# A new merge order of two streams on five engines, new bank loans, and no constant matmuls

## The chip, the cores and the metric

The kernel runs on one core of a Trainium2 chip. A core has a matmul engine (TensorE, PE in the profile, its weight loads PEld), a vector engine (VectorE, DVE), an engine for activation functions (ScalarE, ACT), a general engine (GpSimd, POOL) and an engine that here issues the transfers between memories (SyncE, SP). Each executes its own list of instructions in order; they wait for each other at semaphores. Matmuls write to PSUM, which the kernel uses as eight banks of 512 numbers in each of 128 partitions; operands lie in SBUF. The metric is the device time of one execution in microseconds, and less is better.

## The reference

Eight sequences of 256 tokens with 128 features go through two layers. Cut to what matters:

```python
x = L0_attn_x                                   # (8, 256, 128)
h = layernorm(x) * (1 + ca) + sa
x = x + ga * L0_attn(h)     # 96 keys a query: 64 local, 32 taken by top_k of an index score
h = layernorm(x) * (1 + cb) + sb
x = x + gb * L0_ffn(h)      # 2 x (attention in windows of 64, then a gated MLP)
h = layernorm(x) * (1 + ca1) + sa1
x = x + ga1 * L1_attn(h)    # 16 heads of 8 features, all keys
h = layernorm(x) * (1 + cb1) + sb1
x = x + gb1 * L1_ffn(h)     # 16 experts, 8 chosen per token, and a shared one
```

In `L0_attn` the chosen keys differ from query to query: `idx = top_k(I)`, then `key_c = (c_kv @ W_uk)[bi, idx]`, and likewise for the values. That is the gather of which the text speaks.

## The kernel before

The eight batches run as two streams: stream 0 has batches 0, 2, 4 and 6 with the tile `arena0` and PSUM banks 0 to 3, stream 1 the odd batches with `arena1` and banks 4 to 7. A third stream computes the experts of each batch in the tile `late` and borrows banks of either stream. For every engine a Python generator per stream (`tensor_stream`, `scalar_stream`, `sync_stream` and so on) emits the stream's instructions and yields between steps. The order of the work on an engine is a table written out: `STEPS_IN_TURN` holds, for each engine, pairs of a stream and a number of steps, and `turns(engine)` says whose generator goes next. So the order inside a stream is fixed, and the table alone decides how the streams are merged. All waits are on semaphores with constants; a step that is queued early on an engine holds back what stands behind it until its operands are there.

`LENT` gives for each batch and each of 18 loans the bank that the experts borrow. `BUSY` has for each stream a list of numbers, one for each call of `keep_busy`: so many constant matmuls (`still`, part of the tile `mean_mat`) are queued there, into a bank that the next real matmul overwrites. Their result is never read.

Steps that the text names, with the line in the profile of before:

- Layer normalisation: L597 (subtract the mean by a matmul), ScalarE's square L1269, L604 (variance), ScalarE's L1275 and L1279, VectorE's L1675 and L1678.
- Index scores and choice: VectorE's L1865, L1878, L1882, L1886, and the cast of the chosen indices L1888. SP saves them (L513, L515) and spreads them to all partitions (L524, tile `idxb`); VectorE makes one-hot matrices of them (L1899, L1907, L1908), TensorE gathers with these (L623, L631), VectorE takes the result out (L1920).
- Scores of the gathered keys: L647; SP stores them (L531) and returns them in another shape (L537).
- Attention of the first layer: scores L672, rows normalised by VectorE's L1690, L1695 and L1702, turned by L686 and L692, values L713 and L732.
- Window attention: qkv L805 and L811, turns L819 and L828, scores L747, values L763; its output L1048, and the MLP L1064, L1072, L1083.
- Last attention: L1102, scores L1122 and L1161, VectorE's reduction L2059, values L1141. Experts: L1217, L1226, L1236.

The index save and spread of a stream wait for its L1888 and for the other stream's last gather. ScalarE's functions need tables; a load is put in (L1253, L1255) whenever the next function needs another table than the last one on the engine, so the number of loads depends on the merge.

Of the kernel before, what the change touches and what calls it, by code (L numbers as in the profile page):

```python
# [49 lines left out]
def shape_constants():  # L50
# [44 lines left out]


STEPS_IN_TURN = {
    "pe": ("09120211021204110311031208120a12031203130319091304130212021408130413011303190216031a091408110c130c1408150613021a"
            "0317021a04150518041203160212081307120a140515081902180617021a0115021202180416021202110112021202140214021102120112"
            "0112031201120211011102120211012301110222122202110224012101221122112712022102221103210211011203211106210211011202"  # L100
            "110311012203210322031221061222132116211207142102120a110421012101210222160213211321130212011702140212051505140313"
            "071205110b1101120814061102140113021h021a041505180412051608120c1305120514021208110611021101120217021f041502150215"
            "0112021802180213021202140114011102120112011203120512220121022102210111022111210112241124112412211121022111021121"
            "1203110321021101120312021303211107220321031203211223021321130416021205132102211109120124130421012101210222110213"
            "21132113021601130214051607110311071305110514051102110612081502140115021k0115011604110518041603120a1307110a150715"
            "08140613021a0317021a04150212021801160212021302120214021401110112021201120112031302110312211101210221112302211221"
            "1124032201240222112111210212210611210511210112022212211203112111072203210321031222122102211321130715041421130212"
            "02110713012113211322130421011601210221051704120516081407140a110611011208140611021401150218021h031501120218011601"
            "12031102120d1107110a1405130212081406150218031c021a04120418011602120213021202140214021102120112011203120413231127"
            "122111231124122111231121132n"),  # L110
    "act": ("0d1207120513071c051704130412061402110c14081402130213031803130111021202140212041206120712011307180319021302120313"
            "04180812021204110312051201130214081802120219011402170212031304150512021e0f14031302110313012202120311231103130923"
            "072312231303210221162111211121051b041604220321130512231404110i21022103211402130114211301120413041302160513011505"
            "120a150318021904160112041808120212041106120712011302140512031202160212021201160212021602120313021g0312011303120h"
            "2105210121012104140413071122022113231322112113051221142115051h041221032101211303120523150i1302231102210221032103"
            "1721130312041302110216031203130515051205120213031e021602150115031201130812011108120312021303140a1902110114021602"
            "120313041802120313021g04120e140213031121011202110323120211031123120811042302210321120221132111211205132211211g04"
            "1204220321130312022303150914081422132102150521081402120414051201140214031208120213031802160215031603120118021201"
            "110112081202130b1302110614021402120117021502130313041502120313021f041103120g13211123132314221221112111211322152e"),
    "dve": ("0z0t1409110418041903160118041c071301160214051304110514051404160414011804160415021301110211081307110e140519011805"  # L120
            "17011704140213091503110515081106140412031904130115011e051701150411021504110414041204130411021i052c0323011104210e"
            "2101220d21011102220521012102241203110227032303220121130421110421041r061g2204220515061303211421142202140321051403"
            "21012204211607211422150214011502150314041105130e110514011c051c011704140213091503110c1508110616051401160513011b04"
            "140219031101150311051504110414021i0112011203122b032101210b2106210q24052711211122031307230123132511031a011f041d06"
            "1522062113031221041321142105170511221304110123032101220421140612012114221502190115021107120211031109130511061e05"
            "1g011c06150c1105150711091405120112031701110117051701170414021803110515041104140412021m052b0323012105240j2207220c"
            "1122112208130422042b13032111211a011b041e061822042202150722132214011406142103140516211422140311211301162104220a15"
            "0514041107130c110514011c0516011d0314011302150411061509110c140412031605140117051901150417021503110515041104140412"
            "021g01120114032p11221122132t"),
    "pool": ("0g1g01110h1h0i1i041405220a291b0114250211250f1h0i1i04140d2102291e0111250211250f1h0i1i0414210f291f0123112301210121"  # L130
            "0922061h0i1i04142k"),
    "sp": ("07130216011102220511011721031121041101110116210111022104110111011623"),
}
BUSY = [("e0h4fu00000002000000001000000000c000000001000002200000b000004004020300000100000000000000008000000002000000000000"
         "0202000020040b30066500001000000000000000000000000000000013050000060050000000050000200000000040000010000000000510"
         "0010000000030000004002600800004040000441"),
        ("0a0000g000d00000011000000003405000000000004052000200004000004001000700000000000000100000000000e07330050593002000"
         "2010010300005500000010000000000000000400000040070000000000a0000010007000060800001a000000000000001063010000090000"
         "0200000030000100000103000002000000440a48")]
LENT = ("2302746017403740433723475337266453365645012330121032342475370170565763313302107474015377743132475607130167760102"  # L140
        "01230123201112010201232013120301")


def turns(engine):
# [196 lines left out]
def program(nc, A, out, idx_scratch, score_scratch):  # L341
    ctx = ExitStack()
    with ctx:
# [145 lines left out]
        def lent(b, n):  # L489
            return int(LENT[LOANS * b + n])  # L490

# [87 lines left out]
        def tensor_stream(pe, s):  # L579
# [4 lines left out]

            busy = iter(BUSY[s])

# [1844 lines left out]
```

How the kernel before makes its waits and increments, by code:

```python
    def claim(self, pe, bank, *emptied):  # L195
        if bank in self.returned:
            pe.wait_ge(*self.returned.pop(bank))
        self.emptied[bank] = emptied
# [1 line left out]
    def borrow(self, pe, bank, returned):  # L200
        for wait in self.emptied.pop(bank, ()):
            pe.wait_ge(*wait)
        if bank in self.returned:
            pe.wait_ge(*self.returned.pop(bank))
        self.returned[bank] = returned
# [39 lines left out]
    def wait(self, n=None):  # L245
        self.eng.wait_ge(self.sem, self.n if n is None else n)
# [256 lines left out]
        def sync_stream(sp, s):  # L503
            m = mem[s]
            of = Signals(sig, s)
            at = of.at
            for r in range(ROUNDS):
                b = NS * r + s
                of.r = r
                yield
                sp.wait_ge(*at("top_ready", 1))
                first = LW * RANKS
                sp.dma_start(idx_scratch[s, 0:first].rearrange("(p r) -> p r", r=RANKS), m.topb[LW:P, 0, :])\
                  .then_inc(sig(f"idx_saved{s}"), 16)
                sp.dma_start(idx_scratch[s, first:].rearrange("(p r) -> p r", r=RANKS), m.topb[:, 1, :])\
                  .then_inc(sig(f"idx_saved{s}"), 16)
                yield
                last = before_in_gather(s, r)
                if last is not None:
                    sp.wait_ge(*Signals(sig, last[0]).at("gather_mm", 12, last[1]))
                sp.wait_ge(*at("idx_saved", 32))
                for n in range(3):
                    part = slice(LW * RANKS * n, LW * RANKS * n + LW * RANKS)
```

## Time and profile before

| | |
|---|---|
| median of 3 runs | 1375.53 us (1375.47 to 1381.08) |
| span of the profiled execution | 1374.3 us |
| TensorE busy | 1190.0 us, 87% |
| VectorE busy | 904.1 us, 66% |
| ScalarE busy | 879.0 us, 64% |
| GpSimd busy | 365.7 us, 27% |
| constant matmuls (L590) | 528, 81.2 us busy |
| mean granted clock of TensorE | 0.979 |

Busy time of an engine is the union of its instructions' spans. The granted clock is the share of TensorE's full clock that the chip let through: 1.00 is 2.4 GHz, 0.50 is 1.2 GHz, and a mean between them is a mixture in time. The chain of waits is followed back from the last instruction: at each step to what released it, or to the instruction before it on its engine. Idle time before an instruction is given with the instruction that ended it.

### The profile page before, as it was taken

The page shows a single profiled execution, that of the slowest core. Times are in us where ns is not written, and L with a number is a line of the kernel's source. Part 1 is how long each engine was busy: PE and PEld are TensorE (multiplying, and loading weights), DVE is VectorE, ACT ScalarE, POOL GpSimd, SP SyncE. Part 2 cuts the span into 40 slices and gives each one's busy share as a digit, 9 for nine tenths or more (in the row PEclk, how much of TensorE's full clock was granted, in tenths as well). Part 3 has the DMA queues.
Part 4 walks back from the last instruction along what each step waited for, and adds up shares of the span by engine and source line. Part 5 has one row for each costly group of instructions (what it writes and reads, how often), then busy time and mean ns, then how long its engine had stood idle before and what let it go on. Part 6 is the DMA issues. An engine that isn't in the chain of part 4 may idle for free.

```text
span 1374.3 us, 29830 instructions
## 1 busy us (share of the span) xinstructions
PE 1190.0 (87%) x11362; PEld 834.1 (61%) x11362; DVE 904.1 (66%) x2920; ACT 879.0 (64%) x2273; POOL 365.7 (27%) x580
## 2 busy tenths in 40 slices
PE   7879888968999878987999988987989988887897
PEld 6546555645766556655666755565666665555576
DVE  3866877564675867665677577766477686676534
ACT  3435777647575668854866587764667577784473
POOL 0530333101440422210531132321064042221012
PEclk9899999999999999999999999999999999999999
DMA  8121000000120100000102000000012100000000
GB/s 307 52 74 29 2 1 1 1 5 5 51 76 12 24 1 1 1 1 5 51 23 68 21 6 1 1 1 1 9 52 76 25 12 2 1 1 1 1 1 8
DMA packets 31790, 34.82 MB, mean 25 GB/s; under 512 B 19168, under 2 KB 23712, under 8 KB 31136
## 3 DMA queue, kind: packets, MB, share of 16 engines
q1 hardware_dynamic: 31648, 32.92, 7.9%
q8 instruction: 90, 1.47, 0.5%
q14 instruction: 52, 0.43, 0.1%
HBM read 25.46 MB, written 7.44 MB: 24 GB/s over the span
## 4 chain that ended last, share of the span: by engine, by line
PE 43%; DVE 22%; ACT 19%; DMA 4%; issue 4%; POOL 2%; SPq 2%; POOLq 0%; DVEq 0%; ACTq 0%
ACT arena L1523 5%; ACT arena L1264 4%; DVE small L2059 3%; PE ps L623 3%; DMA idxb<-idx_scratch 3%; PE ps L1226 3%; PE ps L1217 2%; PE ps L805 2%; PE ps L1122 2%; PE ps L1236 2%; PE ps L1141 2%; ACT L1253 2%; PE ps L763 2%; DVE arena L1865 2%; DVE arena L1707 2%
## 5 line engine op out<-in xcount | busy, mean ns | idle before, releaser
L1264 ACT ACTIVATE arena<-ps 128x512 f32<-128x512 f32 (+8 forms) x576 | 258.8, 471 | 191.9 <-PE ps L1141 24.0
L2241 POOL TENSOR_TENSOR arena<-arena 128x512 f32<-128x512 f32 x64 | 81.2, 1280 | 239.0 <-DVE arena L1732 237.7
L1523 ACT ACTIVATE arena<-arena,small 128x128 f32<-128x128 f32 (+1 forms) x256 | 130.0, 512 | 2.3 <-DVE small L1996 2.0
L1707 DVE CUSTOM_DVE_ANT_0 arena<-ps,mask_w_bf 128x128 f32<-128x128 f32 (+1 forms) x256 | 67.6, 320 | 57.0 <-PE ps L747 56.8
L2059 DVE TENSOR_REDUCE small<-ps 128x4 f32<-128x1024 f32 x64 | 75.5, 1219 | 27.2 <-PE ps L1122 26.8
L1576 ACT ACTIVATE arena<-ps 128x512 f32<-128x512 f32 x128 | 66.8, 604 | 33.6 <-PE ps L1161 33.5
L590 PE MATMUL ps<-mean_mat 128*128 128x256 bf16 x528 | 81.2, 287 | 6.3 <-ACT arena L1264 4.0
L686 PE MATMUL ps<-packed,arena 128*128 128x128 f32 x384 | 60.6, 281 | 23.2 <-DVE arena L1702 11.9
L1920 DVE TENSOR_TENSOR gath<-ps,rank_tab 96x512 f32<-96x512 f32 x96 | 62.8, 681 | 25.2 <-PE ps L623 12.6
L1470 ACT ACTIVATE arena<-arena,small 128x224 f32<-128x224 f32 (+1 forms) x128 | 56.7, 449 | 27.8 <-DVE small L1944 27.8
L1226 PEld LDWEIGHTS ps<-w_experts,late 128*128 128x128 f32 x544 | 66.9, 194 | 10.0 <-DVE late L2167 3.9
L1226 PE MATMUL ps<-w_experts,late 128*128 128x128 f32 x544 | 69.8, 280 | 2.7 <-DVE late L2167 2.3
L1695 DVE TENSOR_TENSOR arena<-arena,small 128x512 f32<-128x512 f32 x96 | 68.6, 715 | 3.1
L1217 PE MATMUL ps<-late,w_experts 128*128 128x256 f32 x256 | 67.9, 399 | 2.5 <-DVE late L2111 1.8
L590 PEld LDWEIGHTS ps<-mean_mat 128*128 128x128 bf16 x528 | 50.4, 102 | 31.4 <-issue 14.1
L1236 PE MATMUL ps<-late,w_experts 128*128 128x256 f32 x256 | 65.9, 388 | 2.7 <-DVE late L2111 1.8
L2111 DVE SCALAR_TENSOR_TENSOR late<-ps,late 128x128 f32<-128x128 f32 x128 | 39.7, 364 | 43.1 <-PE ps L1226 41.7
L686 PEld LDWEIGHTS ps<-packed,arena 128*128 128x128 f32 x384 | 42.8, 142 | 40.8 <-issue 26.2
L805 PE MATMUL ps<-w_wqkv,arena 128*128 128x512 f32 x128 | 62.0, 622 | 3.2 <-DVE arena L1685 3.0
L2330 POOL TENSOR_TENSOR late<-late 128x256 f32<-128x256 f32 x24 | 18.4, 766 | 162.3 <-ACT late L1644 162.3
L2218 POOL TENSOR_TENSOR arena<-arena 128x256 f32<-128x256 f32 x16 | 12.0, 752 | 185.3 <-ACT arena L1304 185.3
L623 PE MATMUL ps<-hot_ring,arena 128*96 128x512 bf16 x192 | 52.5, 409 | 9.5 <-DVE gath L1920 6.6
(296 smaller groups left out, 2972.5 us busy)
## 6 DMA issues: line engine op xcount, KB each, us to landing
idxb<-idx_scratch SPq DMA_DIRECT2D x24, 512.0 KB, 5.1
score_scratch<-arena SPq DMA_DIRECT2D x96, 64.0 KB, 1.7
w_experts<-in_experts SPq DMA_DIRECT2D x3, 1088.0 KB, 16.1
w_wqkv<-in_wqkv SPq DMA_DIRECT2D x1, 1536.0 KB, 8.1
arena<-score_scratch SPq DMA_DIRECT2D x96, 16.0 KB, 2.0
arena<-in_x SPq DMA_DIRECT2D x8, 128.0 KB, 2.2
out_x<-late SPq DMA_DIRECT2D x8, 128.0 KB, 1.8
packed<-in_packed SPq DMA_DIRECT2D x2, 503.0 KB, 4.0
```

The lines of the kernel that those rows point to most:

```text
L590: mm(to, still[:, 0:P], still, start=True, stop=True)
L623: last = mm(bank[g % 2][0:GF, :], m.kv_part[i][:, 0, :], hot[n][:, part], start=(i == 0), stop=(n < 2 and i == 2))
L686: last = pe.transpose(bank[2][:, cols(h)], probs[:, h, :], ident[:, :])
L805: mm(bank[2 * k + j], m.sh[:, cols(k)], wqkv[:, l, 512 * j:512 * j + 512], start=True, stop=True)\
L1217: last = mm(bank[:, L * h:L * h + L], experts[:, 0, 4 * i - 3 + 2 * j + h, :], late.hT, start=True, stop=True)
L1226: last = mm(ups[j][:, L * h + P * k:L * h + P * k + P], late.moe_h[:, first:first + P], experts[:, 2, e, :], start=True, stop=True)
L1236: last = mm(ups[j][:, L * h:L * h + L], experts[:, 1, 4 * i - 3 + 2 * j + h, :], late.hT, start=True, stop=True)
L1264: return act.activation(dst, src, ACT.Copy)
L1523: ins = act.activation(probs, probs, ACT.Exp, bias=nb[s][:, i, h:h + 1], scale=cqs[s][:, T, hh_:hh_ + 1], accum_out=ls[s][:, i, h:h + 1])
L1707: ins = dve.tensor_tensor_reduce(masked[:, h, 0:n], bank[h % 2][:, n * (h // 2):n * (h // 2) + n], mask, 1.0, least(h), ALU.add, ALU.max, ...
L2059: st.mark(dve.tensor_reduce(to, src, AX.X, ALU.max))
L2241: ins = pool.tensor_tensor(own, own, turned, ALU.add)
```

## The change

Three tables get new contents; nothing else is touched. The order inside each stream stays, and with it every computation; the merge on all five engines and the borrowed banks are new, and `BUSY` is zero throughout, so that no constant matmul is queued. The number of real instructions is the same on every engine but for two more table loads on ScalarE. The code grows by 13 lines, so line numbers behind the tables are 13 higher after the change.

```diff
 STEPS_IN_TURN = {
-    "pe": ("09120211021204110311031208120a12031203130319091304130212021408130413011303190216031a091408110c130c1408150613021a"
...
+    "pe": ("0111071202120812051208110312031103110811011101120113011103150314051606110111061603130113031301150114031502140212"
...
-    "sp": ("07130216011102220511011721031121041101110116210111022104110111011623"),
...
+    "sp": ("0311021204160211210121051201162103112103120316210311210512011623"),
...
 }
-BUSY = [("e0h4fu00000002000000001000000000c000000001000002200000b000004004020300000100000000000000008000000002000000000000"
...
-LENT = ("2302746017403740433723475337266453365645012330121032342475370170565763313302107474015377743132475607130167760102"
...
+BUSY = [("0000000000000000000000000000000000000000000000000000000000000000000000000000000000000000000000000000000000000000"
...
+LENT = ("2354650710272703346732456237266450366574016232102160732461730170646752323302135670612347746122473630170623733307"
...
```

SP, the first round, from the first return of batch 0's scores on. Before:

```order
L531 DMA score_scratch<-arena0 32x512 x4
L537 DMA arena0<-score_scratch 16x8x32 x4
L531 DMA score_scratch<-arena0 32x512 x4
L537 DMA arena0<-score_scratch 16x8x32 x4
L513 DMA idx_scratch<-arena1 64x32
L515 DMA idx_scratch<-arena1 128x32
L524 DMA idxb<-idx_scratch 128x2048 x3
```

and after:

```order
L544 DMA score_scratch<-arena0 32x512 x4
L550 DMA arena0<-score_scratch 16x8x32 x4
L526 DMA idx_scratch<-arena1 64x32
L528 DMA idx_scratch<-arena1 128x32
L537 DMA idxb<-idx_scratch 128x2048 x3
L544 DMA score_scratch<-arena0 32x512 x4
L550 DMA arena0<-score_scratch 16x8x32 x4
```

The save and the spread of batch 1's indices moved ahead of the second store and return of batch 0's scores.

VectorE, the third round, where the indices of batch 5 arrive while batch 4's rows are normalised (`small0` and `arena0` are batch 4's, `hot_ring` and `idxb` hold batch 5's). Before:

```order
L1899 TENSOR_SCALAR hot_ring<-idxb,packed 128x2048 x2
L1690 RECIPROCAL small0<-small0 128x4
L1695 TENSOR_TENSOR arena0<-arena0,small0 128x4x128
L1702 TENSOR_TENSOR arena0<-arena0,small0 128x4x32
L1907 TENSOR_SCALAR idxb<-idxb,packed 128x2048
```

and after:

```order
L1703 RECIPROCAL small0<-small0 128x4
L2180 TENSOR_TENSOR late<-late,ps 128x512
L1708 TENSOR_TENSOR arena0<-arena0,small0 128x4x128
L1715 TENSOR_TENSOR arena0<-arena0,small0 128x4x32
L1703 RECIPROCAL small0<-small0 128x4
L1912 TENSOR_SCALAR hot_ring<-idxb,packed 128x2048 x2
L1920 TENSOR_SCALAR idxb<-idxb,packed 128x2048
```

The reciprocal and the two multiplications of batch 4's first rows moved ahead of the one-hot matrices that wait for batch 5's indices.

TensorE, the second half of the first round's first window layer (`arena0` is batch 0's, `arena1` batch 1's). Before:

```order
L1048 MATMUL ps<-arena0,w_wo 128x256 x4
L763 MATMUL ps<-arena1 64x128 x4
L686 MATMUL ps<-packed,arena1 128x128 x4
L747 MATMUL ps<-arena1 128x192 x4
L590 MATMUL ps<-mean_mat 128x256 x11
L597 MATMUL ps<-arena0,center_mat 128x256
L763 MATMUL ps<-arena1 64x128 x4
L604 MATMUL ps<-arena0,mean_mat 128x256
L590 MATMUL ps<-mean_mat 128x256 x2
```

and after:

```order
L1061 MATMUL ps<-arena0,w_wo 128x256 x4
L699 MATMUL ps<-packed,arena1 128x128 x4
L760 MATMUL ps<-arena1 128x192 x4
L776 MATMUL ps<-arena1 64x128 x4
L610 MATMUL ps<-arena0,center_mat 128x256
L617 MATMUL ps<-arena0,mean_mat 128x256
L699 MATMUL ps<-packed,arena1 128x128 x4
```

The constants are gone, and batch 0's two normalisation matmuls stand next to each other, one turn and one score step of batch 1 earlier.

## Rows read from the trace of the kernel before

**Rows 1.** The page: span, busy time by engine, the chain by engine.
```profile
span 1374.3 us, 29830 instructions
...
PE 1190.0 (87%) x11362; PEld 834.1 (61%) x11362; DVE 904.1 (66%) x2920; ACT 879.0 (64%) x2273; POOL 365.7 (27%) x580
...
PE 43%; DVE 22%; ACT 19%; DMA 4%; issue 4%; POOL 2%; SPq 2%; POOLq 0%; DVEq 0%; ACTq 0%
```

**Rows 2.** Waits of TensorE: us in total, times, longest us.
```profile
PE ps L1122 <- DVE arena L2065: 21.3, 16, 1.9
...
PE ps L686 <- DVE arena L1702: 11.9, 11, 2.9
```

**Rows 3.** Groups by line: busy us, mean ns, idle us before them with releasers.
```profile
L590 PE MATMUL ps<-mean_mat 128*128 128x256 bf16 x528 | 81.2, 287 | 6.3 <-ACT arena L1264 4.0 <-ACT arena L1345 1.4 <-DVE arena L1717 0.7
...
L1255 ACT ACT_TABLE_LOAD x42 | 53.9, 1283 | 0.8
```

**Rows 4.** Chain in order of time: start us, us, what; first and last constants.
```profile
107.95 0.33 PE ps L590 x2
...
1336.50 0.87 PE ps L590 x8
```

**Rows 5.** Timeline at two runs of constants: start us, us, engine, line, operation.
```profile
246.30 0.29 DVE L1685 COPY arena<-arena 64x255 f32<-64x255 f32 x1
...
247.38 1.38 PE L590 MATMUL ps<-mean_mat 128*128 128x256 bf16 x11
248.60 0.60 PE L597 MATMUL ps<-arena,center_mat 128*128 128x256 f32 x2
...
590.54 0.41 DVE L1678 TENSOR_SCALAR arena<-arena,modT 128x256 f32<-128x256 f32 x1
...
591.01 1.35 PE L1102 MATMUL ps<-arena,packed 128*128 128x256 f32 x5
```

**Rows 6.** Clock: the core, a gap, two stretches (busy us by engine, granted clock, DMA).
```profile
core 0: 1374.3 us, clock 0.979
...
192.98 0.66 PE L763 MATMUL ps<-arena 128*64 128x128 f32 x8 [1.78 <-ACT arena L1264]
...
193.94:197.35 3.41, 3.41 (x5) 1.33 (x4) 1.35 (x3) 2.53 (x10) 0.56 (x1) 0.50 0.00 0
...
940.00:960.00 20.00, 13.68 (x177) 9.35 (x175) 11.11 (x18) 12.37 (x25) 2.09 (x2) 1.00 0.00 1
```

**Rows 7.** Timeline of SP and of L1888 where indices are saved and spread.
```profile
77.19 0.28 DVE L1888 CAST arena<-arena 128x64 bf16<-128x64 uint32 x1
...
77.93 2.46 SPq L537 DMA_DIRECT2D arena<-score_scratch  x4
80.44 0.60 SPq L513 DMA_DIRECT2D idx_scratch<-arena  x1
...
401.86 2.47 SPq L537 DMA_DIRECT2D arena<-score_scratch  x4
404.44 2.54 SPq L524 DMA_DIRECT2D idxb<-idx_scratch  x3
...
1053.36 0.48 SPq L513 DMA_DIRECT2D idx_scratch<-arena  x1
...
1054.51 1.85 SPq L531 DMA_DIRECT2D score_scratch<-arena  x4
```

**Rows 8.** Timeline of VectorE and TensorE where indices of another batch arrive.
```profile
407.74 0.66 PE L686 MATMUL ps<-packed,arena 128*128 128x128 f32 x4 [1.13 <-DVE arena L1702]
...
732.14 0.76 DVE L1899 TENSOR_SCALAR hot_ring<-idxb,packed 128x2048 bf16<-128x2048 bf16 x1 [2.29 <-DMA idxb<-idx_scratch]
...
735.18 0.29 DVE L1702 TENSOR_TENSOR arena<-arena,small 128x128 f32<-128x128 f32 x1
...
735.52 0.66 PE L686 MATMUL ps<-packed,arena 128*128 128x128 f32 x4 [2.88 <-DVE arena L1702]
...
1067.07 0.66 PE L686 MATMUL ps<-packed,arena 128*128 128x128 f32 x4 [2.91 <-DVE arena L1702]
```

More of the change, by code:

```diff
@@ L97 @@
 STEPS_IN_TURN = {
-    "pe": ("09120211021204110311031208120a12031203130319091304130212021408130413011303190216031a091408110c130c1408150613021a"
[L99 to L129, printed above, removed]
@@ L130 @@
-    "pool": ("0g1g01110h1h0i1i041405220a291b0114250211250f1h0i1i04140d2102291e0111250211250f1h0i1i0414210f291f0123112301210121"
-            "0922061h0i1i04142k"),
-    "sp": ("07130216011102220511011721031121041101110116210111022104110111011623"),
-}
-BUSY = [("e0h4fu00000002000000001000000000c000000001000002200000b000004004020300000100000000000000008000000002000000000000"
[L135 to L139, printed above, removed]
@@ new lines @@
+    "dve": ("110b110z0g120d110213021a021101130112021a011501120113011403110211021103110115031201150111031205120413041303110115"
+            "0118021303130111011102110111011101110111011708110811011105110112011105120111011202130111011703120218021503120314"
+            "061102140214041103110711061202120111011103190212031501140314021b01130118061302120513041101112104130411011i210625"
+            "02270621110721022101210721042107110222042202110225120111032206230122011221012202231202210613011b0213011101110121"
+            "120117211e011122012109110121120115011301211101210112031302140121041102120222110222041204112111011421022116021301"
+            "12011402140315071201110711051106140115011201110112021c0113011102130112021101140211051101140513071103120811041402"
+            "1305150214011103160115011101110111011101130215011101130216021105110113031204110112011i031403211226022604210d210l"
+            "22062503210123122101210111211102110424031323011122110121021221190312011101150216011201211801142113210921031b2111"
+            "0121130311011101110211021102110112210121022101122102220315220422051422011101120116011101110112011605140411071101"
+            "11051107120212011201170111021m0212021503150912061202110211061206130713011102140113011102110117031701110111031502"
+            "1901120412021202120311041402110211021m03210325012201250122012203210b210f2104210222110121061121112301122102210924"
+            "0121032112211125110211011101140213011501180212021301182112210116210221021105112101110211211622140112021201120313"
+            "041203130212221221112112011202122113011221110112031122091402110111051308120712041105110214011101150213021b021b03"
+            "13011302150211031101110312011106120e1101120211011103130416011101140113021101160116011101110313021101120215011405"
+            "120311051401110112031h01120112032q11211223122s"),
@@ new lines @@
+    "pool": ("02110511091d01120h19011808110913011e0211021221110522022106221125011701152112230226110g1h03110e1b0116021101130521"
+            "0222072714011a012311221121032201210d211f01130i1h0314032105210221052311241a011323112111220521012102210911011h0h12"
+            "211f031101132k"),
+    "sp": ("0311021204160211210121051201162103112103120316210311210512011623"),
+}
+BUSY = [("0000000000000000000000000000000000000000000000000000000000000000000000000000000000000000000000000000000000000000"
+         "0000000000000000000000000000000000000000000000000000000000000000000000000000000000000000000000000000000000000000"
+         "0000000000000000000000000000000000000000"),
+        ("0000000000000000000000000000000000000000000000000000000000000000000000000000000000000000000000000000000000000000"
+         "0000000000000000000000000000000000000000000000000000000000000000000000000000000000000000000000000000000000000000"
+         "0000000000000000000000000000000000000000")]
@@ L144, in turns @@
+LENT = ("2354650710272703346732456237266450366574016232102160732461730170646752323302135670612347746122473630170623733307"
+        "02310132203712471527355367250637")
 def turns(engine):
```

29 lines of the change are left out of this document (28 added, 1 removed).

## The prediction, made before the changed kernel had run

> **What bounds the kernel now.** I read the page first: what each engine is busy with, and the chain that ended last. TensorE is busy for 1190.0 of 1374.3 us, but it is only 43% of the chain; VectorE and ScalarE together have 41% [rows 1]. So no engine is simply full. The two batches in flight hand work from engine to engine, every engine takes it in a fixed order, and what counts is who stands in front of whom. Then I read the waits of TensorE by releaser. The largest is the last layer's scores waiting for VectorE's reductions (21.3 us), then the attention's turns waiting for VectorE's normalised rows (L686, 11.9 us in 11 waits, the longest 2.9 us) [rows 2]. Over the whole timeline of the engine, idle stretches of at least 0.15 us come to 173 us in 208 places, from 7.2 us at the start to 0.9 us near the end. Third, the groups by line: 528 constant matmuls (L590) are 81.2 us of TensorE's busy time [rows 3].
>
> The profiled execution's span is 1374.3 us; the median of the runs shown is 1375.5 us, 1.2 us more, and I add that to every sum by starting from 1375.5.
>
> **The constants left out.** A constant matmul is queued ahead of a real one that waits, so it costs time only when it is still running once the real one's operands are there. Counted back to back, the 110 runs of them take about 71 us. On the chain that ended last they make 27 pieces with 17.6 us in all; the first and the last are shown [rows 4]. That is the most that leaving them out can save in the old order. At the least it saves nothing: where eleven of them end, at 591.01, the next matmul starts at once, but VectorE's L1678 that it needs was done only at 590.95 [rows 5]. The opposite case stands there too: at 247.38 eleven constants hold back L597 until 248.60, though its last operand was ready at 246.59; all 1.2 us are lost [rows 5]. Comparing the end of the releaser with the start of the next matmul for each of the 27 pieces leaves about 11 us of true delay. I take **-11 us**, bounds 0 and -17.6. The new order for this second place also brings L597 and L604 together, so that L604's wait for ScalarE has no matmul to cover it; such a wait is paid in the gap term below.
>
> **The clock without them.** The mean granted clock is 0.979, so about 58 us of the span ran at the lower level of 1.2 GHz, in 12 stretches; one is 193.94 to 197.35, 3.41 us at 0.50 with TensorE busy throughout, just after an idle gap of 1.78 us in front of L763 [rows 6]. One such stretch costs at most half of its 3.41 us, 1.7 us. A gap alone does not decide it: 940 to 960 stayed at 1.00 with TensorE busy for only 13.68 of 20 us [rows 6]. In the timeline 34 idle gaps of at least 1.4 us stand against those 12 stretches, about one in three. Without the constants, 15 runs and their neighbouring idle join to gaps of that size; six lie in the first 85 us, where TensorE waits for the input, ScalarE, VectorE and POOL in any case, nine behind. One in three of nine is 3; with two for shorter gaps I count 5 new stretches, 8.5 us of TensorE time, and take **+6 us** of it on the chain, bounds 0 and +25 (all fifteen).
> The Trainium skill (TensorE: Matmul & The Clock Gate, section "Why this matters for your kernels") tells the reader to leave no idle gaps between bursts of matmuls because the clock then falls back. [...]
>
> **The new order on SP.** The second stream's gather waits for a chain of two transfers: its indices are saved, then spread to all partitions. In batch 1 the indices were ready at 77.47 (VectorE's L1888), but SP was still issuing another return of scores from 77.93 and issued the save at 80.44: 2.97 us late [rows 7]. The new order puts save and spread ahead of that return. In batch 3 the spread went out at 404.44, right behind a return of 2.47 us that began at 401.86 [rows 7]; the return now stands behind it, which gains between 0 and 2.5 us, as the saves had to land in that time too. I take 1. Batch 5 gains at most 0.9 us in the same way. In batch 7 the order goes against it: the save was issued at 1053.36, and one store of scores that ran from 1054.51 for 1.85 us [rows 7] now stands ahead; that costs up to 2.5 us. Sum **-3 us**, bounds 0 (the late returns then hold back the first stream's rows) and -5.
>
> **The new order on VectorE and TensorE.** Half of the real instructions on each engine stand where they stood (47% on TensorE, 54% on VectorE), and the pairing of stages is the same; nothing is redone at large. The moves that I can price best are on VectorE at the gathers. In batch 4, VectorE waited for the spread indices of the other stream until 732.14, ran L1899, and only then normalised stream 0's rows (L1690, L1695, L1702, done at 735.47); TensorE's L686 sat idle for 2.88 us until then [rows 8]. The new order puts the three ahead of L1899. It does so in batches 2 and 6 too, where L686 had waited 1.13 and 2.91 us [rows 8]. These three are 6.9 us. Elsewhere moves go both ways: of 217 places where TensorE idled or ran constants (228 us), the new order puts net work in front, up to the size of the gap, for 51 us, and takes it away for 33 us; at TensorE's 43% of the chain the difference of 18 is 8 us. These two ways of counting overlap, so I take **-9 us** in all, bounds +14 (33 at 43%, nothing won) and -22 (51 at 43%). The largest wait, L1122 behind VectorE's reductions [rows 2], has the same rows around it in both orders and stays.
>
> **Table loads and banks.** ScalarE loads its tables in whatever order the steps come: the new order needs 2 more loads at 1283 ns [rows 3], 2.6 us, of which I put **+1 us** on the chain; bounds 0 and +2.6. The new bank loans change which bank the experts' matmuls use, not their number; these lines waited little for a bank before, and I cost the loans at nothing. If that cover goes, an expert step waits for one eviction, and the page of the changed kernel would show L1217 or L1236 behind a releaser of the other stream.
>
> **Sum:** 1375.5 - 11 + 6 - 3 - 9 + 1 = 1359.5, so **1360 us**.
>
> **The rivals.**
> *Slower: the clock.* If all nine later gaps fall (9 x 1.7 = 15 us), half of the six early ones do too (5 us), the constants turn out mostly hidden (-5.5) and the moves win nothing, the sum is 1375.5 + 20 - 5.5 + 1 = 1391 us. For it: the fall after 1.78 us [rows 6]. Against it: as many gaps of that size without a fall, and the rows at 940 [rows 6]. With constants at -11 and no gain from the moves it ends above the old time by over 0.5% from 10 new stretches on the chain on. [...]
> *No change: hidden anyway.* The constants filled time in which nothing could run, the moves win at one place and lose at the next, and what ends last is a fixed round trip between engines: -3 (constants) - 3 (SP) + 4 (clock) + 1 gives 1374.5 us. For it: half of the instructions have not moved, and the largest wait is untouched. Against it: the 17.6 us on the chain.
> *Much faster: the moves carry over.* Every wait that VectorE's and SP's order made (18 us: 11.9 for L686 and some 6 for the spreads) goes, the constants give their full 17.6, and few stretches fall (+2): 1375.5 - 35 + 2 = 1342 us. Against it: what goes at one engine is usually late next at another by most of it.
> That the change doesn't do what it says is no rival here: not one constant is left in TensorE's order.
>
> **How the numbers follow.** The forecast (1352 to 1368) has a chance of 0.45, much faster 0.15, hidden anyway 0.23, slower by the clock 0.17. About 0.5%, 6.9 us, is what a measurement of this kernel can tell from no change; so faster (below 1368.6) is 0.45 and 0.15, **0.60**, same **0.23**, slower (above 1382.4) **0.17**. The range reaches into the rivals on both sides until about one in ten is left out at each end: **1340 to 1387 us**.
>
> **What would show it.** Right: L590 gone and TensorE idle longer than before in sum, while its real matmuls end earlier; about 17 stretches at the lower level and a mean clock near 0.97; in batch 1 the save of the indices issued within 1 us of L1888; L686 behind L1702 well under 11.9 us; 85 table loads on ScalarE's two lines where there were 83. Wrong: a mean clock below 0.955 would mean the clock rival; L1122, L763 and L604 growing by what the constants gave back would mean that they were hidden; a gain above 25 us would mean that the moves are worth more than the rows of single waits show.

## The result, and the profile after

The changed kernel takes 1408.13 us (median of 3 runs, 1403.38 to 1415.92): 1.0254 times the kernel before, 95% interval 1.0203 to 1.0305. The forecast was 1360 us with a range to 1387; the change made the kernel 2.5% slower. Lines of `after` are those of before plus 13. Its page (span, busy time by engine, the chain by engine):

```profile
span 1414.1 us, 28834 instructions
...
PE 1177.5 (83%) x10834; PEld 818.5 (58%) x10834; DVE 893.3 (63%) x2920; ACT 878.5 (62%) x2275; POOL 366.0 (26%) x580
...
PE 59%; ACT 17%; DVE 16%; issue 4%; POOL 3%; DMA 2%; SPq 1%; POOLq 0%; DVEq 0%; ACTq 0%
```

528 constants with 81.2 us [rows 3] went, yet TensorE is busy for only 12.5 us less, and its share of the chain rose from 43% [rows 1] to 59%. The real matmuls have become slower. The clock tells why. The core as a whole:

```profile
core 0: 1414.1 us, clock 0.947
```

and two stretches of it (length, busy us by engine, granted clock, DMA):

```profile
132.08:145.73 13.65, 13.13 (x53) 8.82 (x52) 5.68 (x23) 4.21 (x15) 0.00 (x0) 0.50 0.00 1
234.48:244.72 10.24, 8.92 (x13) 4.37 (x14) 5.49 (x15) 2.80 (x9) 1.31 (x2) 0.50 0.00 0
```

A mean clock of 0.947 over 1414.1 us means 2 x 0.053 x 1414.1 = 150 us at 1.2 GHz, against 58 us before (0.979 [rows 6]). These are single executions. The three of the changed kernel have clocks of 0.947 to 0.956, 140 us at 1.2 GHz in the mean; the 106 executions of the kernel before that were made beside the experiments have 0.960 to 0.986, 77 us in the mean. TensorE's timeline inside and ahead of these two stretches:

```profile
124.10 0.71 PE L685 MATMUL ps<-arena 64*128 64x128 f32 x8 [0.69 <-ACT arena L1277]
...
131.48 0.66 PE L699 MATMUL ps<-packed,arena 128*128 128x128 f32 x4 [0.65 <-DVE arena L1715]
132.18 1.22 PE L610 MATMUL ps<-arena,center_mat 128*128 128x256 f32 x2
...
137.19 1.12 PE L699 MATMUL ps<-packed,arena 128*128 128x128 f32 x4
...
229.33 1.46 PE L1085 MATMUL ps<-arena,w_w 128*128 128x256 f32 x6
...
234.51 2.93 PE L1096 MATMUL ps<-arena,w_w 128*128 128x256 f32 x6 [1.70 <-DVE arena L2040]
238.73 6.66 PE L818 MATMUL ps<-w_wqkv,arena 128*128 128x512 f32 x8 [1.29 <-DVE arena L1698]
```

Six matmuls of one shape take 1.46 us at the full clock (L1085) and 2.93 us at half of it (L1096). In the 8 us ahead of the stretch of 13.65 us no gap is longer than 0.69 us, and TensorE works in 13.13 of its 13.65 us. The waits of TensorE (us in total, times, longest us) and the table loads:

```profile
PE ps L699 <- DVE arena L1708: 14.7, 12, 2.1
PE ps L776 <- ACT arena L1277: 14.4, 17, 3.5
PE ps L855 <- POOL arena L2242: 14.0, 4, 7.1
PE ps L617 <- ACT arena L1282: 13.9, 22, 1.4
PE ps L1135 <- DVE arena L2078: 12.7, 12, 1.8
...
PE ps L699 <- DVE arena L1715: 5.8, 8, 1.8
...
PE ps L699 <- DVE arena L1711: 5.0, 7, 1.2
...
L1268 ACT ACT_TABLE_LOAD x43 | 55.2, 1283 | 0.8
L1266 ACT ACT_TABLE_LOAD x42 | 53.9, 1283 | 0.7
```

L1135, and L699 behind L1715, wait 12.7 and 5.8 us instead of 21.3 and 11.9 [rows 2]; L699 behind L1708 and L855 behind POOL wait 14.7 and 14.0 us instead of 4.3 and 4.8. The rows of before for these:

```profile
PE ps L686 <- DVE arena L1698: 6.0, 7, 2.2
...
PE ps L842 <- POOL arena L2229: 4.8, 3, 3.0
...
PE ps L686 <- DVE arena L1695: 4.3, 6, 1.8
```

The same three multiplications normalise the rows of both of the first layer's attentions. The last of them is L1715 (L1702 before) where gathered keys are attended, and L1708 or L1711 (L1695 or L1698 before) in the windows. So L699 waits less at the gathers, 5.8 us instead of 11.9, and more in the windows, 19.7 instead of 10.3: 25.5 us behind normalised rows in all, where it was 22.2. The timeline of ScalarE shows a wait that the prediction had nowhere, 6.84 us at L1353:

```profile
235.08 0.53 ACT L1536 ACTIVATE arena<-arena,small 128x192 f32<-128x192 f32 x1
235.52 0.18 ACT L1536 ACTIVATION_READ_ACCUMULATOR arena<-arena,small 128x1 f32 x1
242.55 0.60 ACT L1353 ACTIVATE arena<-ps 128x512 f32<-128x512 f32 x1 [6.84 <-PE ps L818]
...
248.04 0.54 ACT L1536 ACTIVATE arena<-arena,small 128x192 f32<-128x192 f32 x1
```

L1536 is the exponential of the window softmax (L1523 before). Batch 0's next four stand behind L1353, a square of batch 1's keys, which waits for L818, which is the slow one above. In the kernel before the eight exponentials run in one row with only two evictions among them, and the square (L1340) follows them. And SP, where batch 1's indices are saved:

```profile
83.57 0.23 DVE L1901 CAST arena<-arena 128x64 bf16<-128x64 uint32 x1
...
83.83 0.48 SPq L526 DMA_DIRECT2D idx_scratch<-arena  x1
```

The save goes out at once, 0.03 us after the cast has ended at 83.80, where it was 2.97 us late [rows 7]. But the cast itself ends 6.33 us later than before (77.47 [rows 7]), so the save still goes out later than the 80.44 of before.

### The profile page after: what moved, and what is told of

Same layout as the page of the kernel before. It is cut to its first block, busy times and chain, and to the rows that moved or that the text cites. A ratio compares the mean times of both kernels' runs of the same rounds, so it can differ in the third digit from the quotient of the medians.

```text
span 1414.1 us, 28834 instructions
## 1 busy us (share of the span) xinstructions
PE 1177.5 (83%) x10834; PEld 818.5 (58%) x10834; DVE 893.3 (63%) x2920; ACT 878.5 (62%) x2275; POOL 366.0 (26%) x580
## 4 chain that ended last, share of the span: by engine, by line
PE 59%; ACT 17%; DVE 16%; issue 4%; POOL 3%; DMA 2%; SPq 1%; POOLq 0%; DVEq 0%; ACTq 0%
ACT arena L1536 4%; ACT arena L1277 4%; PE ps L1230 4%; PE ps L636 4%; PE ps L1239 3%; PE ps L818 3%; PE ps L1249 3%; ACT arena L1589 3%; DVE small L2072 3%; PE ps L699 2%; DVE arena L1720 2%; PE ps L760 2%; PE ps L1174 2%; PE ps L776 2%; PE ps L1154 2%
## 5 line engine op out<-in xcount | busy, mean ns | idle before, releaser
L1277 ACT ACTIVATE arena<-ps 128x512 f32<-128x512 f32 (+7 forms) x576 | 257.8, 470 | 212.0 <-PE ps L784 23.3
L1536 ACT ACTIVATE arena<-arena,small 128x128 f32<-128x128 f32 (+1 forms) x256 | 129.6, 510 | 2.6 <-DVE small L2009 2.2
L699 PE MATMUL ps<-packed,arena 128*128 128x128 f32 x384 | 65.0, 295 | 27.7 <-DVE arena L1708 14.7
L699 PEld LDWEIGHTS ps<-packed,arena 128*128 128x128 f32 x384 | 46.0, 150 | 50.7 <-issue 29.8
L818 PE MATMUL ps<-w_wqkv,arena 128*128 128x512 f32 x128 | 66.7, 657 | 4.8 <-DVE arena L1698 3.2
L1708 DVE TENSOR_TENSOR arena<-arena,small 128x512 f32<-128x512 f32 x96 | 68.7, 715 | 2.7
L1282 ACT ACTIVATE arena<-ps 128x256 f32<-128x256 f32 x48 | 18.3, 382 | 74.6 <-PE ps L610 74.6
L2180 DVE TENSOR_TENSOR late<-late,ps 128x512 f32<-128x512 f32 x64 | 43.6, 683 | 32.7 <-PE ps L1249 32.4
L760 PE MATMUL ps<-arena 64*128 64x192 f32 (+1 forms) x512 | 56.4, 342 | 7.4 <-DVE small L2009 4.1
```

Source lines behind the costliest of these rows:

```text
L699: last = pe.transpose(bank[2][:, cols(h)], probs[:, h, :], ident[:, :])
L760: last = mm(bank[j][:, n * i:n * i + n], m.qT[rows_, 2 * half + i, cols(T)], m.kT[rows_, 2 * half + i, key_cols(T)], start=True, stop=True)
L818: mm(bank[2 * k + j], m.sh[:, cols(k)], wqkv[:, l, 512 * j:512 * j + 512], start=True, stop=True)\
L1277: return act.activation(dst, src, ACT.Copy)
L1536: ins = act.activation(probs, probs, ACT.Exp, bias=nb[s][:, i, h:h + 1], scale=cqs[s][:, T, hh_:hh_ + 1], accum_out=ls[s][:, i, h:h + 1])
```

## The experiments

The two theories after the result: **clock** (without constants TensorE falls to the lower clock more often, and that is the loss) and **merge** (the new order makes waits of its own). The tables can be exchanged in part: the steps of each stream are the same, and the two orders differ in some 200 to 250 groups of steps on each of TensorE, ScalarE and VectorE, with the same steps done between the groups, so that single groups can be put in the other order. The new loans were not tried apart from the new merge: they give banks back in an order that only it follows. All ratios are to runs of the kernel before on the same chip; "us" is the ratio less 1, times 1375.5. "Own constants" are constants placed anew where TensorE idles in that order. The clock is that of the one profiled execution; the executions of a run differ among themselves by up to 0.026.

| run | ratio (95%) | us | clock |
|---|---|---|---|
| changed kernel | 1.0254 (1.0203 to 1.0305) | +34.9 | 0.947 |
| e1 old merge, no constants | 1.0098 (1.0062 to 1.0134) | +13.5 | 0.954 |
| e2 new merge, old constants | 1.0244 (1.0211 to 1.0277) | +33.6 | 0.956 |
| e3 before, new SP | 0.9992 (0.9968 to 1.0016) | -1.1 | 0.979 |
| e4 changed, old SP | 1.0313 (1.0273 to 1.0353) | +43.1 | 0.945 |
| e5 new merge, own constants | 1.0089 (1.0055 to 1.0122) | +12.2 | 0.979 |
| e6 old merge, own constants | 0.9956 (0.9931 to 0.9980) | -6.1 | 0.974 |
| e7 changed, old POOL | 1.0302 (1.0264 to 1.0340) | +41.5 | 0.944 |
| e8 = e5, one stretch old | 1.0042 (1.0014 to 1.0070) | +5.8 | 0.985 |
| e9 = e5, 33 steps old | 1.0040 (1.0011 to 1.0069) | +5.5 | 0.979 |
| e10 = e6, new start and SP | 0.9938 (0.9915 to 0.9961) | -8.5 | 0.979 |
| e11 = e10, new VectorE, 3 places | 1.0014 (0.9993 to 1.0036) | +1.9 | 0.975 |
| e12 changed, 33 steps old | 1.0206 (1.0175 to 1.0236) | +28.3 | 0.953 |
| e13 = e8, old from 515 us on | 0.9983 (0.9952 to 1.0015) | -2.3 | 0.977 |
| e14 = e8, two more stretches old | 0.9970 (0.9939 to 1.0001) | -4.1 | 0.982 |
| e15 = e10, new VectorE, 2 places | 0.9974 (0.9942 to 1.0005) | -3.6 | 0.972 |

### Constants and clock: e1, e2, e5, e6

e1, the kernel before without its constants:

```diff
-BUSY = [("e0h4fu00000002000000001000000000c000000001000002200000b000004004020300000100000000000000008000000002000000000000"
+BUSY = [("0000000000000000000000000000000000000000000000000000000000000000000000000000000000000000000000000000000000000000"
...
```

> The old merge and the old bank loans, with every constant matmul left out; the constants' results are never read, so nothing of the computation is missing. Theory (clock): the constants held the clock, and leaving them out is what cost the 33 us. Then this kernel is as slow as the changed one, 1395 to 1415 us, with 22 or more stretches at 1.2 GHz (12 before, 28 in the changed kernel) and a mean granted clock of 0.945 to 0.96. Rival (merge): the constants were mostly a cost and the new order is what is slow; then this comes at 1360 to 1376 us, with a clock of 0.97 or more. Both in part: 1377 to 1394 us, and the new merge costs the rest.

e2, the changed kernel with that first table:

```diff
-BUSY = [("0000000000000000000000000000000000000000000000000000000000000000000000000000000000000000000000000000000000000000"
+BUSY = [("e0h4fu00000002000000001000000000c000000001000002200000b000004004020300000100000000000000008000000002000000000000"
...
```

> The new merge and the new loans, with the old numbers of constants at the same calls of each stream (528 in all; in the new order they stand at the same steps of their stream, but not always at an idle place of TensorE). Theory (clock): much of the loss comes back though the places were not chosen for this order: 1378 to 1392 us, fewer than 22 stretches, clock above 0.96. If the new order is better by itself as predicted (12 us for its moves), it can end at 1365 to 1378. Rival (merge): the constants only add work in front of real matmuls: 1403 to 1420 us.

e1 is 13.5 us slower than before, with 0.954: the case "both in part". So the constants are worth 13.5 us in the old order, net of what they cost. The 11 us that leaving them out was to save aren't seen: three waits that the prediction named as the sign of constants that were hidden grew by 11.9 us in sum. L1122 went from 21.3 [rows 2] to 22.4; the others in e1, and then in the kernel before:

```profile
PE ps L1122 <- DVE arena L2065: 22.4, 17, 1.9
PE ps L763 <- ACT arena L1264: 19.0, 15, 2.2
PE ps L604 <- ACT arena L1269: 14.9, 23, 1.2
...
PE ps L763 <- ACT arena L1264: 14.0, 15, 1.8
PE ps L604 <- ACT arena L1269: 9.1, 17, 1.1
```

e2 gains nothing; its time lies in the rival's range. The old numbers stand at the same steps of their streams, but TensorE no longer idles there: 64 of the 110 calls, with 235 of the 528 constants, stand where it idles less than 0.15 us in the changed kernel. The clock, 0.954 to 0.967 in its six executions, is hardly above the changed kernel's. That says nothing yet on the merge; for it both merges need constants at their own idle places:

```diff
-BUSY = [("0000000000000000000000000000000000000000000000000000000000000000000000000000000000000000000000000000000000000000"
+BUSY = [("l0f2yz000b000000000002000000000000300a04d0000c0000000402302055003040000000000000000000000a0000000068000036007000"
...
```

> The new merge and loans, with constants put where TensorE itself idles in the new order: at each call ahead of which the profile of the changed kernel shows a gap of at least 0.3 us, as many as fit into the gap less 0.2 us at 0.112 us each (928 in all, at 147 calls). Clock theory: the whole loss is the clock, the first runs of old constants in the new order only stood at the wrong places; then the clock comes back to 0.975 or more and the time to 1366 to 1382 us. Merge theory: taking the constants out of the old order cost 13 us (measured), the other 20 us are the new merge's own; then the clock comes back too, but the time stays at 1388 to 1400 us. Third case: constants at idle places do not hold the clock (below 0.965), and the time stays above 1400 us.

> The old merge and loans, with constants by the same rule from the profile of the old order without constants (828 in all, at 122 calls, instead of the 528 of before). Control for the run before it: both merges with constants by one rule. Expected by both theories: clock 0.975 or more, 1368 to 1382 us. What tells them apart is the difference of the two: under 8 us by the clock theory, 14 us or more by the merge theory.

e5 has its clock back (0.976 to 0.983; the kernel before beside it 0.964 to 0.981), and is 22.7 us faster than the changed kernel (34.9 - 12.2): that is the clock's part, net of what the constants cost, for 150 - 2 x 0.021 x 1390.2 = 92 us less at 1.2 GHz, about a quarter of a microsecond each. The 12.2 us that are left, and 18.3 us against e6 (intervals apart), are the own part of the merge and its loans. Both theories hold, and neither alone. e6 beats the kernel before by 0.44%.

The kernel before gives the same price without any change of its code. Over its 106 executions, a microsecond more at 1.2 GHz goes with 0.26 us more of time (0.20 to 0.31 in the five series; correlation 0.79). That shows that the two go together, not which comes first. By this price, an estimate, the 41 us more of e1 (119 against 78 in the mean) are about 11 of its 13.5 us, and the 63 us more of the changed kernel about 16 of its 34.9. e5 has 18 us less than the kernel before beside it, so at that kernel's clock the merge would cost nearer 17 us than 12.2, close to the 18.3 against e6.

### SyncE and POOL: e3, e4, e7

e3 puts the new order on SP into the kernel before, e4 the old one into the changed kernel, e7 the old order on POOL:

```diff
-    "sp": ("07130216011102220511011721031121041101110116210111022104110111011623"),
+    "sp": ("0311021204160211210121051201162103112103120316210311210512011623"),
```

> The kernel before, with only the order on SyncE of the changed kernel; four other engines, constants and loans as before. The prediction's term: -3 us (0 to -5), so 1371 to 1376 us, with batch 1's index save issued within 1 us of the cast of its indices. Rival: the late returns hold back the first stream's rows of gathered scores, and TensorE's matmuls behind them wait: 1376 to 1382 us.

> The changed kernel with the order of before on SyncE; no constants, new merge on the other four engines. If SyncE's new order gains its 3 us in the new merge, this is 3 us slower than the changed kernel: 1406 to 1411 us. If SyncE's order is part of the loss, it is faster than the changed kernel: 1395 to 1402 us. The clock theory expects no more than 3 us either way and a clock within 0.005 of the changed kernel's.

```diff
-    "pool": ("02110511091d01120h19011808110913011e0211021221110522022106221125011701152112230226110g1h03110e1b0116021101130521"
+    "pool": ("0g1g01110h1h0i1i041405220a291b0114250211250f1h0i1i04140d2102291e0111250211250f1h0i1i0414210f291f0123112301210121"
...
```

> The changed kernel with the order of before on POOL alone (no constants). In the changed kernel's profile TensorE waits 14.0 us in 4 places at L855 for POOL's L2242, the longest 7.1 us; if POOL's new order is what makes the merge slower, this comes at 1388 to 1398 us; if not, within 4 us of the changed kernel (1404 to 1412 us).

SP's order gains 1.1 us in the old merge (interval -4.4 to +2.2). In the new one the ratios say 8 us for SP's and 6.6 us for POOL's, with intervals that overlap the changed kernel's. The times of e4 and e7, 1421 and 1422 us, lie above every range that was set for them. Neither new order is the cause of the loss, as the kernel isn't faster with the old one in its place; the 7.1 us wait of L855 behind POOL is no loss that POOL's old order would mend.

### The place: e8, e9, e12

When each step ends in e5 is compared with the same step in e6. At 215 us e5 is 2 us ahead, at 270 us 8 us behind. e8 takes the old order in that stretch, e9 only the steps around the wait of 6.83 us; the streams of ScalarE's 13 steps in a row, and of TensorE's 5, 7 and 8:

```diff
-act 1 0 1 1 0 1 0 1 1 1 1 0 0
+act 0 0 0 0 0 1 1 1 1 1 1 1 1
-pe 0 0 1 1 1
+pe 1 1 1 0 0
...
-pe 1 0 1 1 1 0 0
+pe 0 0 0 1 1 1 1
...
-pe 0 0 0 0 0 0 0 1
+pe 1 0 0 0 0 0 0 0
```

> The kernel of the run with the new merge and its own constants (1390.8 us), with the old merge and the old merge's own constants in one stretch only: the second half of the first round's first window layer and what follows it (219 to 272 us; 28 groups of steps on TensorE, ScalarE, VectorE and POOL). Step by step, the new merge with own constants is 2 us ahead of the old one with own constants at 215 us and 8 us behind at 270 us. Theory (the merge loses 10 us in this stretch): 1379 to 1384 us. Rival (the loss there is made up later in any case, what ends last is elsewhere): 1387 to 1393 us.

> The same kernel (new merge, its own constants) with only 13 steps of ScalarE and 20 of TensorE in the old order: in the profile of the new merge ScalarE waits 6.83 us at L1353 (a square of batch 1's queries and keys, behind TensorE's L818) while four softmax activations (L1536) of batch 0 that are ready stand behind it; they run 9 us later than in the old merge. Theory (this one place makes most of the 10 us of that stretch): 1380 to 1385 us. Rival (the place was only where the lower clock of that stretch showed, or VectorE's order makes it): 1387 to 1393 us.

e9 gives all that e8 gives: 6.7 us by ratio, e8 6.4. The interval of each overlaps the end of e5's, so neither is certain alone; two kernels with the same step moved agree. Its timeline, ScalarE and TensorE:

```profile
226.00 1.56 PE L1096 MATMUL ps<-arena,w_w 128*128 128x256 f32 x6 [1.70 <-DVE arena L2040]
227.83 0.66 PE L776 MATMUL ps<-arena 128*64 128x128 f32 x8 [0.26 <-ACT arena L1277]
...
228.80 0.54 ACT L1536 ACTIVATE arena<-arena,small 128x192 f32<-128x192 f32 x1
...
228.85 3.70 PE L818 MATMUL ps<-w_wqkv,arena 128*128 128x512 f32 x8 [0.37 <-DVE arena L1698]
...
230.93 0.58 ACT L1353 ACTIVATE arena<-ps 128x512 f32<-128x512 f32 x1
```

and the stretch around it, columns as above:

```profile
224.00:240.00 16.00, 12.23 (x74) 7.46 (x72) 13.88 (x37) 11.94 (x31) 6.98 (x10) 1.00 0.00 0
```

The exponentials run ahead of the square, and ScalarE doesn't wait. L776 stands in what was a gap, and L818 takes 3.70 us instead of 6.66 at a clock of 1.00. So the place is order and clock at once: idle TensorE, half clock, a late L818, a ScalarE that waits for it with ready work behind. How the 6.7 us divide between the two was not measured; e9 has 9 us less at 1.2 GHz than e5 in the mean (52 against 61), which by the price above is about 2 of them. e12 makes the same edit in the changed kernel:

> The changed kernel as it is (no constants at all), with only the 13 steps of ScalarE and 20 of TensorE around the late softmax activations in the old order. With constants this one place was worth 9.6 us (1390.8 to 1381.2). Theory (the place costs the same without constants; the merge's part and the clock's part add): 1396 to 1401 us. Rival (without constants the idle places around it hide it, or new gaps take the clock again): 1403 to 1410 us.

Its time lies in the rival's range, but by ratio it is 6.6 us faster than the changed kernel, as e9 was than e5. The intervals overlap, so this run alone decides nothing.

### The rest of the merge: e13, e14

e13 takes the old merge, with the old loans of batches 2 to 7, from 515 us on; e14 takes it in two more stretches, 560 to 680 and 790 to 960 us, with the new loans. One of the groups of e14, ScalarE's at 576 us, by streams:

```diff
-act 1 1 1 1 1 0 1 1 0 0 1 1 0
+act 0 1 1 0 0 1 1 0 1 1 1 1 1
...
```

> The new merge with its own constants until 515 us, without the stretch 219 to 272 us, and the old merge with its own constants and the old bank loans of batches 2 to 7 from there on. It tells the loss behind 515 us (step by step another 13 us between 520 and 1270 us, in steps of 1 to 3 us) from anything that the new loans or the new start cost. Theory (the rest of the loss lies behind 515 us): 1364 to 1371 us, against 1380.7 with the new merge there. Rival (the two merges differ little behind 515 us and the profile's drift is chance): 1376 to 1382 us.

> The kernel with the old stretch at 219 to 272 us (1380.7 us), with two more stretches of the old merge, 560 to 680 and 790 to 960 us; the new loans throughout. Step by step the new merge loses 3 us in the first and 5 us in the second. Theory (small losses at many places, which add): 1371 to 1375 us. Rival (one other place, outside these, makes the rest): 1378 to 1383 us.

e14 is 9.9 us below e8, with intervals apart, e13 8.1 us, with intervals that just touch; e13's time, 1374.0 us, lies between its two ranges. So the loss behind 515 us is real and lies in those two stretches (68 groups on TensorE, 52 on ScalarE, 50 on VectorE, 9 on POOL, with the constants that go with them), not in the loans, which e14 keeps. Which of the groups make it was not tried.

### What the new merge gains: e10, e11, e15

e10 is e6 with the new order of the first 200 us, of 475 to 505 us and on SP; its constants are those of the merge that stands there:

```diff
-    "sp": ("07130216011102220511011721031121041101110116210111022104110111011623"),
+    "sp": ("0311021204160211210121051201162103112103120316210311210512011623"),
...
```

> A candidate to beat both kernels: the old merge, loans and own constants (1371.7 us), with the new merge and its own constants in the first 200 us and from 475 to 505 us, and the new order on SyncE. Step by step the new merge is 4 us ahead of the old at 170 us and gains 3 us more around 500 us. Theory (gains of the new merge add up where they are kept): 1362 to 1368 us. Rival (they are taken back at the next fixed round trip): 1369 to 1374 us.

It is the fastest kernel of this study, 0.62% below the kernel before; against e6 the intervals overlap. Its executions also have 14 us less at 1.2 GHz than the kernel before beside them, about 4 of its 8.5 us by the price above. e11 and e15 then put the new VectorE order into e10 at the gathers, the move that the prediction priced; batch 4, by operations:

```diff
-L1899 TENSOR_SCALAR hot_ring<-idxb,packed 128x2048 x2
 L1690 RECIPROCAL small0<-small0 128x4
+L2167 TENSOR_TENSOR late<-late,ps 128x512
 L1695 TENSOR_TENSOR arena0<-arena0,small0 128x4x128
 L1702 TENSOR_TENSOR arena0<-arena0,small0 128x4x32
+L1690 RECIPROCAL small0<-small0 128x4
+L1899 TENSOR_SCALAR hot_ring<-idxb,packed 128x2048 x2
 L1907 TENSOR_SCALAR idxb<-idxb,packed 128x2048
...
```

> The last candidate (old merge with the new start, 1367.2 us), with the new order on VectorE alone at the three places where the prediction priced it: batches 4, 2 and 6, whose first rows are then normalised ahead of the one-hot matrices of the other stream (L1690, L1695, L1702 before L1899; groups of 41, 11 and 27 steps). The prediction's count for these three: -6.9 us at most, so 1360 to 1364 us if the waits that it removes are lost time. Rival (the other stream's gather, now behind them, is late by as much): 1365 to 1371 us.

> The fastest kernel so far (1367.2 us) with the new order on VectorE at two of the three gathers only, batches 4 and 6 (11 and 27 steps). At the third, batch 2, the group also moves an expert's sum (L2167) that waits 3.23 us for TensorE's L1236 ahead of ready work, so that run could not show what the three multiplications bring. The prediction's count for these two places: 2.88 and 2.91 us, so 1361 to 1363 us. Rival (the wait moves to the other stream's gather): 1366 to 1371 us.

e11 loses 10.4 us. At the first place VectorE now waits for TensorE, and TensorE then waits longer for the very rows that were to come earlier (in e10 the same wait is 1.03 us; lines are those of before plus 2):

```profile
401.57 0.69 DVE L2169 TENSOR_TENSOR late<-late,ps 128x512 f32<-128x512 f32 x1 [3.23 <-PE ps L1238]
...
404.93 1.11 PE L688 MATMUL ps<-packed,arena 128*128 128x128 f32 x4 [3.17 <-DVE arena L1704]
```

The group also moves an expert's sum (L2167 before) ahead of ready work, while TensorE's old order brings its matmul late. So e11, slower than both of its ranges, doesn't show what the multiplications bring. e15 leaves that place out and gains nothing either: 0.9974 against 0.9938, with intervals that overlap. The count of the prediction, 5.8 us, would be 0.9896, below the interval's end of 0.9942.

But e15 could not have shown that gain. e10's constants stand where TensorE idles in the old order without constants, which is also just ahead of the matmuls that take these rows: 14 of them at batch 4, 28 at batch 6. They fill the waits that the prediction counted; behind L1704, L688 waits no longer than 1.03 us anywhere in e10. e15 changes VectorE's order alone and leaves the constants there. At batch 6:

```profile
1060.59 0.82 DVE L1704 TENSOR_TENSOR arena<-arena,small 128x128 f32<-128x128 f32 x1
...
1063.06 1.03 PE L1219 MATMUL ps<-late,w_experts 128*128 128x256 f32 x4
1063.93 3.22 PE L592 MATMUL ps<-mean_mat 128*128 128x256 bf16 x28
1066.98 0.60 PE L688 MATMUL ps<-packed,arena 128*128 128x128 f32 x4
```

The rows are done at 1061.41 and TensorE's work ahead of them at 1064.09, yet L688 starts at 1066.98: the constants hold it for the 2.9 us that were to be won. What the move brings without them was not tried.

## Why the prediction was wrong, point by point

- **The constants, -11, and the clock without them, +6.** Together -5; in the old order they measured +13.5 (e1), in the new one +22.7 (changed kernel against e5). This is the step that failed first, and as far as the runs show in both of its terms. The saving of 11 us isn't seen: by the price above the clock alone makes 11 of e1's 13.5 us, an estimate, and the waits at L1122, L763 and L604 grew there by 11.9 us (in the changed kernel, with its other order, they are 3.4 us less than before). The clock was undersized. Five new stretches were forecast, 17 in all at about 3.4 us. The changed kernel has 28, up to 13.65 us long. The prediction counted from gaps of 1.4 us and more, with two stretches for shorter ones; in the trace of before each stretch at 1.2 GHz but the last has such a gap in the 8 us ahead of it. Without constants it no longer holds: in e1 8 of 24 stretches, in the changed kernel 15 of 28 have none there, and gaps of at least 1.4 us behind 100 us are as many as before (30 against 29). What grew is the sum of TensorE's idle time between its first and last matmul, 169 to 222 us. Why the clock fell stays open, as that sum doesn't decide it either: e6 has 127 us of it and 71 us at 1.2 GHz, the kernel before 169 and 58. The sign named for the clock rival, a mean clock below 0.955, is there in the profiled execution.
- **The upper bound of the clock, +25.** With constants that save nothing it covers the measured 22.7 us, but by luck. It stood for fifteen stretches of 3.41 us, 51 us at 1.2 GHz, at half their time each; there were 92 us more, at a quarter.
- **The rule of the Trainium skill** that the prediction set beside this (TensorE: Matmul & The Clock Gate, section "Why this matters for your kernels": no idle gaps between bursts, or the clock falls back) pointed the right way. It is a rule on long gaps, longer than any of the nine later ones that were joined; the trace has falls after gaps of 0.69 us and less, as at 132.08.
- **The moves on VectorE and TensorE, -9.** With SyncE's -3 and the tables' +1 the new order was to gain 11 us; it cost 12.2 us against the kernel before (e5) and 18.3 us with constants placed by one rule in both orders (e6). The term counted work in front of the places where TensorE idles; it never asked what stands in front on ScalarE, which the prediction prices for its tables alone. There the 6.84 us stand (e9). The bounds, +14 to -22, hold the first value and not the second. L1122, the largest wait, which was said to stay, fell from 21.3 to 12.7 us, and the kernel was slower all the same.
- **VectorE at the gathers, -6.9 of these.** The wait fell as forecast, L699 behind L1715 from 11.9 to 5.8 us. In the windows, which the term left out, it rose by 9.4 us. What the three waits alone were worth stays open, as e11 and e15 don't measure it.
- **SyncE, -3.** Save within 1 us of the cast: 0.03 us. The gain in the old merge is within the error of the term (e3).
- **Tables, +1.** 85 loads of 1283 ns, as forecast; what they cost in time was not measured.
- **Loans, nothing.** Not separated from the merge; e14 recovers the loss with the new loans in place.
- **The rivals.** "Slower: the clock" named the clock, though by longer gaps than those it fell after, and its 1391 us held the moves at zero. The case in which the clock and the merge both lose was not among them, so the range ended 21 us short.

## What to carry to other kernels

A filler's worth is not what it delays but what the engine's clock does without it: leave it out of the old order first and measure that alone, and place it anew whenever the order changes. Fillers at another order's idle places gave nothing (e2), and fillers left in a wait that a move removes can hold the engine for as long as the wait did (e15). In a new merge of in-order engines, look on every engine, not only on the one that bounds, for a step that waits while ready work of the other stream stands behind it; one such step on ScalarE cost about as much as the whole gain that was forecast from three shorter waits. When a wait shrinks at one place, add up the same wait at all places before calling it a gain.

## What was not expected of the hardware

The clock fell after idle gaps of 0.69 us and less, and stayed at 1.2 GHz for 13.65 us in which TensorE worked for 13.13. Before the change no stretch was longer than 10.24 us, and most were 3.41 us. A microsecond at 1.2 GHz cost the kernel about a quarter of a microsecond, though TensorE was busy for 83 to 87% of the time.
